# The first loads in three transfers, the router bias among the constants, the broadcast rows behind the expert weights

## The chip, the cores and the metric

The program runs on all 8 cores of one Trainium2 chip, one sequence of the batch on each, with no exchange between them. Each core has a matrix engine (TensorE), three engines for elementwise work (VectorE, ScalarE, GpSimd), a queue that issues transfers (SyncE, SP in the rows) and 16 DMA engines that move bytes between memory and the core. The metric is the device time of the slowest core, in microseconds. Before the change it is 91.04 us (median of three runs, 91.01 to 91.47).

## The reference

For each of 8 sequences of 256 tokens with 256 channels, four blocks follow one another, each as layernorm(x + block(x)):

```
r, i = sigmoid(x Wa^T + ba), sigmoid(x Wx^T + bx)          # block 1: gated recurrence over the tokens
a = exp(-8 softplus(-Lam) r);  h_t = a_t h_(t-1) + sqrt(1 - a_t^2) i_t x_t
h = x down_w + down_b                                       # block 2: 8 experts, two of them a token
logits = x router_w + router_b - cost
out = sum of both choices: gate_k * sum_e expert_e(h masked) + 0.1 shared(h)
out = out up_w + up_b + gelu(x) core_w + core_b
out = (q * decayed sum of k v) / (q . decayed sum of k)     # block 3: linear attention, 16 heads, w_out
hidden = silu(x W1^T) * (x W3^T);  out = fwht(hidden) W2^T  # block 4: Walsh-Hadamard transform ahead of W2
```

Of block 2 the change touches where `router_b` comes from, and when `up_b` and `core_b` arrive. Of block 1 it touches how x and the gate weights Wa and Wx arrive. Of block 4 it matters that W2 is itself put through Hadamard steps on VectorE (the butterflies) while block 2 runs.

## The kernel before

Each core treats its 256 tokens as two halves of 128. Each engine has one list of instructions, written out by hand, and goes through it strictly in order; engines wait for one another by semaphores. The order of the work is that of these lists.

All weights lie in one wide tile `w` of 128 partitions (`weights_sb`), of which each transfer fills a range of columns. SyncE issues the loads in the order of lines 242 to 261: the vectors of biases (15 KB), the first half of Wa, x of half 0, the second half of Wa, Wx, x of half 1, the constants (identity, Hadamard matrix, some small rows, 268 KB), the second biases of the experts, and then the large weights. Each transfer has a semaphore, and its reader waits for it.

The names that matter:
- `gate_products` (L270) on TensorE makes the gates of block 1 for half h and gate g; it waits for x and for its weights.
- `turn_y` (L328) on TensorE transposes the sum of state and x of one half; for half 1 it stands ahead of `second(0, 4)` and of the core product (`core`, L417).
- `router_bias` (L1113) on VectorE subtracts the experts' costs from the router bias and waits for `rows_loaded` and `cst_loaded`. The rows are one line of 520 numbers (up_b, core_b, router_b), read once for each of the 128 partitions by one transfer (L255).
- `copy(x1_t[0], ...)` (L865, called in L1136) brings the transposed x1 out of PSUM. The down projection (L340), the logits and the experts of half 0 read it.
- `butterflies(0, 0)` (L1070, called in L1140) is the first Hadamard step on W2; it waits for `w2_loaded`, the landing of W2's 1024 KB.
- `output_bias` (L1237) on GpSimd adds up_b and core_b and waits for `rows_loaded`.

The part of VectorE's list that the prediction speaks of:

```
            router_bias()
            copy(x1_t[0], x1_turn[0], x1_copied[0])
            step_input(1)
            routing(0, 0)
            scans(1)
            butterflies(0, 0)
            states(1)
```

Behind it come the rest of the routing of half 0 and the experts' sums.

## Time and profile before

| | us |
|---|---|
| median of three runs | 91.04 |
| profiled execution | 90.8 |
| its span, slowest core (core 7) | 89.0 |
| spans of the 8 cores | 86.0 to 89.0 |
| TensorE busy on core 7 | 76.8 (86%) |
| VectorE busy | 58.9 (66%) |
| ScalarE busy | 45.2 (51%) |
| chain that ended last: TensorE | 54% |
| chain that ended last: VectorE | 16% |
| chain that ended last: transfers | 15% |

The span runs from a core's first instruction to its last; the profiled execution's own time is 1.8 us more. Busy shares are averages over stages that are limited by different things, so they only say where to look. The chain is followed back from the last instruction, at each step to what released it; its shares say on what the end waited. Moments in the rows are in us from the start of the span.

### The profile page before, as it was taken

Reading aid. Unit: us, or ns where it says so; the run is one execution under the profiler, and the core shown is the slowest. Engines: PE = TensorE matmul, PEld = TensorE weight load, DVE = VectorE, ACT = ScalarE, POOL = GpSimd, SP = SyncE. Lnnn points to the kernel's source line nnn. Section 1 sums busy time; section 2 is a strip of 40 time slices with the busy share of each in tenths; the row PEclk is TensorE's granted clock in tenths of the full one; section 3 lists DMA queues with packets and bytes.
Section 4 is the critical chain, followed back from the end, with each engine's and each line's share of the span. In section 5 each row is a group of like instructions: output and inputs, shape, how many; then the busy total and the mean of one; then the engine's idle time right before and its main releaser. Section 6 shows DMA issues by size and latency. Waiting matters only on the chain.

```text
span 89.0 us, 1580 instructions; the slowest of 8 cores (86.0 to 89.0 us)
## 1 busy us (share of the span) xinstructions
PE 76.8 (86%) x544; PEld 69.6 (78%) x544; DVE 58.9 (66%) x202; ACT 45.2 (51%) x122; POOL 12.4 (14%) x25
## 2 busy tenths in 40 slices
PE   5387999916979799998998989999999999999920
PEld 2086999906969699997898769899998879999900
DVE  0662573905989989695999778179797832529650
ACT  6692999282736376799970610464313242212720
POOL 7700001303000390002000212020003010001100
PEclk9999999999999999999999999999999999999997
DMA  0889999999999991000000000000000000000101
GB/s 7 152 180 231 288 312 263 117 304 327 337 315 331 361 401 55 0 7 0 0 0 0 0 0 0 7 4 0 0 0 0 0 0 7 0 0 0 59 0 59
DMA packets 3161, 9.18 MB, mean 103 GB/s; under 512 B 457, under 2 KB 1490, under 8 KB 2642
## 3 DMA queue, kind: packets, MB, share of 16 engines
q1 hardware_dynamic: 3154, 9.09, 34.6%
q8 instruction: 4, 0.07, 0.3%
q14 instruction: 3, 0.02, 0.1%
HBM read 8.83 MB, written 0.26 MB: 102 GB/s over the span
## 4 chain that ended last, share of the span: by engine, by line
PE 54%; DVE 16%; DMA 15%; SPq 6%; issue 4%; POOL 1%; ACT 1%; DVEq 0%; POOLq 0%
PE bank L493 16%; DMA rows_sb<-in_rows 15%; PE bank L505 8%; PE bank L406 7%; PE bank L381 6%; SPq L237 4%; PE bank L447 3%; DVE w_sums L1079 3%; PE bank L480 2%; PE bank L424 2%; PE bank L337 2%; PE bank L295 2%; PE bank L344 1%; PE bank L467 1%; PE bank L353 1%
## 5 line engine op out<-in xcount | busy, mean ns | idle before, releaser
L493 PE MATMUL bank<-x_turned,weights_sb 128*128 128x128 f32 x128 | 16.0, 276 | 0.0
L493 PEld LDWEIGHTS bank<-x_turned,weights_sb 128*128 128x128 f32 x128 | 15.5, 192 | 0.4 <-ACT x_turned L653 0.2
L713 ACT ACTIVATE expert_hidden<-bank,vectors_sb 128x128 f32<-128x128 f32 x42 | 12.7, 374 | 4.4 <-PE bank L381 4.1
L406 PE MATMUL bank<-weights_sb,expert_hidden 128*128 128x128 f32 x80 | 12.2, 280 | 0.5 <-ACT expert_hidden L713 0.4
L381 PE MATMUL bank<-gelu_h,weights_sb 128*128 128x128 f32 x84 | 11.8, 277 | 0.0
L406 PEld LDWEIGHTS bank<-weights_sb,expert_hidden 128*128 128x128 f32 x80 | 10.5, 191 | 1.3 <-ACT expert_hidden L713 0.7
L381 PEld LDWEIGHTS bank<-gelu_h,weights_sb 128*128 128x128 f32 x84 | 10.8, 192 | 0.3 <-ACT gelu_h L704 0.2
L279 PEld LDWEIGHTS bank<-x_turned,weights_sb 128*128 128x128 f32 x32 | 7.0, 330 | 4.3 <-DMA x_turned<-in_x_t 3.5
L741 ACT ACTIVATE expert_hidden<-bank 128x128 f32<-128x128 f32 x16 | 4.3, 275 | 10.9 <-PE bank L493 10.8
L279 PE MATMUL bank<-x_turned,weights_sb 128*128 128x128 f32 x32 | 7.5, 430 | 2.4 <-DMA x_turned<-in_x_t 1.9
L1226 POOL TENSOR_TENSOR ln_rstd<-ln_rstd,neg_half 128x1 f32<-128x1 f32 x7 | 4.0, 567 | 38.4 <-DVE ln_rstd L893 38.4
L1020 DVE SCALAR_TENSOR_TENSOR expert_hidden<-expert_hidden,bank 128x128 f32<-128x128 f32 x16 | 4.5, 280 | 7.3 <-ACT expert_hidden L741 7.3
L505 PE MATMUL bank<-weights_sb,expert_hidden 128*128 128x256 f32 x32 | 8.6, 380 | 0.0
L447 PE MATMUL bank<-x_turned,weights_sb 128*128 128x128 f32 x48 | 6.0, 277 | 0.1
L447 PEld LDWEIGHTS bank<-x_turned,weights_sb 128*128 128x128 f32 x48 | 5.6, 192 | 0.3 <-DVE x_turned L867 0.3
L505 PEld LDWEIGHTS bank<-weights_sb,expert_hidden 128*128 128x128 f32 x32 | 5.5, 191 | 0.5
L964 DVE SCALAR_TENSOR_TENSOR mixture<-bank,gates_tok,mixture 128x128 f32<-128x128 f32 x14 | 4.8, 346 | 1.3 <-PE bank L406 1.0
L657 ACT ACT_TABLE_LOAD x4 | 5.1, 1283 | 0.8 <-PEq L1313 0.7
L1024 DVE TENSOR_TENSOR expert_hidden<-bank,expert_hidden 128x128 f32<-128x128 f32 x16 | 4.7, 291 | 0.5
L1079 DVE TENSOR_TENSOR w_sums<-weights_sb 128x1024 f32<-128x1024 f32 x4 | 4.8, 1215 | 0.0
L323 PE MATMUL bank<-weights_sb,gelu_of_b_spread 128*128 128x128 f32 x40 | 4.8, 275 | 0.0
L323 PEld LDWEIGHTS bank<-weights_sb,gelu_of_b_spread 128*128 128x128 f32 x40 | 4.6, 192 | 0.0
(153 smaller groups left out, 119.6 us busy)
## 6 DMA issues: line engine op xcount, KB each, us to landing
weights_sb<-in_weights SPq DMA_DIRECT2D x4, 1024.0 KB, 21.4
weights_sb<-in_weights SPq DMA_DIRECT2D x2, 768.0 KB, 12.9
weights_sb<-in_weights SPq DMA_DIRECT2D x2, 512.0 KB, 9.0
weights_sb<-in_weights SPq DMA_DIRECT2D x1, 384.0 KB, 17.3
consts_sb<-in_consts SPq DMA_DIRECT2D x1, 268.0 KB, 6.4
weights_sb<-in_weights SPq DMA_DIRECT2D x1, 264.0 KB, 9.6
rows_sb<-in_rows SPq DMA_DIRECT2D x1, 260.0 KB, 13.1
weights_sb<-in_weights SPq DMA_DIRECT2D x2, 128.0 KB, 3.4
```

The source lines that it names most:

```text
L279: last = pe.matmul(gate_out(h, g, c), w[:, col:col + P], x[:, kt, at(h)], start=kt == 0, stop=kt == CT - 1)
L323: last = pe.matmul(idle_bank[:, 0:L], b1_spread[:].rearrange("p t l -> p (t l)")[:, at_row:at_row + P], w[:, EW2[e] + j * P:EW2[e] + (j + ...
L381: pe.matmul(first_bank[n][:, 0:P], w[:, col:col + P], h_gelu[h][:], start=True, stop=True).then_inc(hid_z[h].sem, 1)
L406: last = pe.matmul(outs[n % 2][:, 0:L], hid[h][:, t, :], w[:, EW2[e] + j * P:EW2[e] + (j + 1) * P], start=j == 0, stop=j == HID[e] // P - 1)
L447: last = pe.matmul(bk[:, c * P:(c + 1) * P], w[:, col:col + P], x2_t[h][:, kt, :], start=kt == 0, stop=kt == CT - 1)
L493: last = pe.matmul(in_ring(h, j)[:, g * P:(g + 1) * P], w[:, col:col + P], x3_t[h][:, kt, :], start=kt == 0, stop=kt == CT - 1)
L505: last = pe.matmul(ff_out[h][:, 0:D], ff_hid[h][:, j, :], w[:, W2 + j * D:W2 + (j + 1) * D], start=j == 0, stop=j == FT - 1)
L657: act.activation(ser[:, 4, 0:1], of[:, :], function).then_inc(table_loaded.sem, 1)
L713: act.activation(hid[h][:, t, :], first_bank[h * NT + t][:, 0:P], ACT.Gelu, bias=b).then_inc(hid_ready[h].sem, 1)
L964: ins = dve.scalar_tensor_tensor(out=mix[h][:], in0=bk, scalar=gate_tok[h][:, ORDER[o]:ORDER[o] + 1], in1=mix[h][:], op0=ALU.mult, op1=ALU ...
L1024: dve.tensor_tensor(ff_hid[h][:, j, :], in_ring(h, j)[:, P:2 * P], ff_t[h][:, j, :], ALU.mult).then_inc(ff_ready[h].sem, 1)
L1079: dve.tensor_tensor(dst[:, :, minus, :], src[:, :, 0, :], src[:, :, 1, :], ALU.subtract if minus else ALU.add).then_inc(butterfly.sem, 1)
```

## The change

The host now lays x of half 0, the gate weights, x of half 1 and the constants side by side in one tensor `start`, and the kernel's wide tile has the same columns in front. Three transfers load them: x of half 0 with the first half of Wa (256 KB), the rest of Wa with Wx (384 KB), x of half 1 with the constants (400 KB). The router bias is a tile of the constants, repeated by the host for every partition. The vectors are loaded by a transfer that ScalarE issues ahead of its first instruction. The transfer of the broadcast rows (now 512 numbers) stands behind the second part of the experts' first weights (`ew1b`, 768 KB), which stood behind W2 before.

```diff
+X0 = _cols(CT * P)
 WA = _cols(CT * D)
+WA_MID = WA + CT * P
 WX = _cols(CT * D)
+X1_COLS = _cols(CT * P)
+CST = _cols(CCOLS)
+START_COLS = _at
 DOWN = _cols(CT * L)
...
-        x = sb("x_turned", [P, CT, seq])
+        x = [w[:, lo:lo + CT * P].rearrange("p (c t) -> p c t", c=CT) for lo in (X0, X1_COLS)]
...
-            sp.dma_start(vec[:], vectors).then_inc(vec_loaded.sem, 16)
-            load(WA, WA + CT * P, wa_loaded[0])
-            load_x(0)
-            load(WA + CT * P, WX, wa_loaded[1])
-            load(WX, DOWN, wx_loaded)
-            load_x(1)
-            sp.dma_start(cst[:], consts).then_inc(cst_loaded.sem, 16)
+            load_start(X0, WA_MID, x0_wa_loaded)
+            load_start(WA_MID, X1_COLS, wa_wx_loaded)
+            load_start(X1_COLS, START_COLS, x1_cst_loaded)
...
             load(EW2_END, EW1_MID, ew1a_loaded)
+            load(EW1_MID, EW1_END, ew1b_loaded)
             sp.dma_start(row[:], rows.partition_broadcast(P)).then_inc(rows_loaded.sem, 16)
             load(W2, W2_END, w2_loaded)
-            load(EW1_MID, EW1_END, ew1b_loaded)
             load(EW1_END, UP_END, core_loaded)
...
+            act.dma_start(vec[:], vectors).then_inc(vec_loaded.sem, 16)
             act.wait_ge(setup_pool.sem, setup_pool.nth(0))
...
             def router_bias():
-                dve.wait_ge(rows_loaded.sem, 16)
-                dve.wait_ge(cst_loaded.sem, 16)
-                link(dve.tensor_tensor(bias_r[:, :], row[:, 2 * D:2 * D + E], cst[:, C_COST:C_COST + E], ALU.subtract))
+                dve.wait_ge(x1_cst_loaded.sem, 16)
+                link(dve.tensor_tensor(bias_r[:, :], cst[:, C_BIAS:C_BIAS + E], cst[:, C_COST:C_COST + E], ALU.subtract))
```

SyncE's list at the start, before; `in_x_t` is x with channels in front, `in_b_rows` the second biases of the experts:

```order
L242 DMA vectors_sb<-in_vectors 128x30
L237 DMA weights_sb<-in_weights 128x256
L240 DMA x_turned<-in_x_t 128x2x128
L237 DMA weights_sb<-in_weights 128x256
L237 DMA weights_sb<-in_weights 128x512
L240 DMA x_turned<-in_x_t 128x2x128
L248 DMA consts_sb<-in_consts 128x536
L250 DMA bias_part<-in_b_rows 9x128
```

SyncE's list at the start and up to the rows, now; 128x1024 is the first part of the second expert weights:

```order
L244 DMA weights_sb<-in_start 128x512
L244 DMA weights_sb<-in_start 128x768
L244 DMA weights_sb<-in_start 128x800
L253 DMA bias_part<-in_b_rows 9x128
L247 DMA weights_sb<-in_weights 128x1024
```

Seven transfers ahead of the biases have become three, and the one of the vectors has left this list for ScalarE's.

SyncE's list in the middle, before: second expert weights (128x1024, 128x1536), down and router weights (128x528), first part of the first expert weights (128x1024), rows, W2 (128x2048), second part of the first expert weights (128x1536), core weights (128x768):

```order
L237 DMA weights_sb<-in_weights 128x1024
L237 DMA weights_sb<-in_weights 128x1536
L237 DMA weights_sb<-in_weights 128x528
L237 DMA weights_sb<-in_weights 128x1024
L255 DMA rows_sb<-in_rows 128x520
L237 DMA weights_sb<-in_weights 128x2048
L237 DMA weights_sb<-in_weights 128x1536
L237 DMA weights_sb<-in_weights 128x768
```

The same place now:

```order
L247 DMA weights_sb<-in_weights 128x1024
L247 DMA weights_sb<-in_weights 128x1536
L247 DMA weights_sb<-in_weights 128x528
L247 DMA weights_sb<-in_weights 128x1024
L247 DMA weights_sb<-in_weights 128x1536
L259 DMA rows_sb<-in_rows 128x512
L247 DMA weights_sb<-in_weights 128x2048
L247 DMA weights_sb<-in_weights 128x768
```

The 128x1536 of the first expert weights has moved ahead of the rows and of W2; W2 is the third of these three instead of the second. The lists of TensorE, VectorE and GpSimd have the same instructions in the same order.

## Rows read from the trace of the kernel before

**Rows 1.** Cores: span and mean granted TensorE clock.

```profile
core 0: 86.6 us, clock 0.996
...
core 5: 88.9 us, clock 0.992
...
core 7: 89.0 us, clock 0.993
```

**Rows 2.** Chain of waits, core 7: start us, us, what.

```profile
6.79 13.15 DMA rows_sb<-in_rows
...
20.16 0.43 DVE x_turned L867
```

**Rows 3.** Timeline, core 7: start us, us, instruction, [idle before <-releaser].

```profile
19.96 0.17 DVE L1116 TENSOR_TENSOR bias_router<-rows_sb,consts_sb 128x8 f32<-128x8 f32 x1 [2.07 <-DMA rows_sb<-in_rows]
...
20.73 0.68 PE L344 MATMUL bank<-x_turned,weights_sb 128*128 128x128 f32 x4 [2.67 <-DVE x_turned L867]
...
23.35 1.20 DVE L1079 TENSOR_TENSOR w_sums<-weights_sb 128x1024 f32<-128x1024 f32 x1
...
24.46 0.42 DVE L887 TENSOR_TENSOR x_plus_state<-state,x_turned 128x256 f32<-128x256 f32 x1
...
25.01 0.38 PE L331 MATMUL bank<-consts_sb,x_plus_state 128*128 128x128 f32 x2
...
26.37 0.89 PE L424 MATMUL bank<-weights_sb,gelu_x_turned 128*128 128x256 f32 x3 [0.53 <-issue]
```

**Rows 4.** Timeline of VectorE, core 5.

```profile
23.26 1.20 DVE L1079 TENSOR_TENSOR w_sums<-weights_sb 128x1024 f32<-128x1024 f32 x1
```

**Rows 5.** Timeline of VectorE, core 0.

```profile
20.96 1.20 DVE L1079 TENSOR_TENSOR w_sums<-weights_sb 128x1024 f32<-128x1024 f32 x1
```

**Rows 6.** Transfers of cores 7 (two) and 5: count, KB, us to landing.

```profile
consts_sb<-in_consts SPq DMA_DIRECT2D x1, 268.0 KB, 6.4
...
weights_sb<-in_weights SPq DMA_DIRECT2D x1, 768.0 KB, 16.6
...
weights_sb<-in_weights SPq DMA_DIRECT2D x1, 768.0 KB, 17.2
```

**Rows 7.** SyncE's issues, cores 7 (three) and 5: start us, us, transfer.

```profile
0.73 0.38 SPq L242 DMA_DIRECT2D vectors_sb<-in_vectors  x1
1.16 0.42 SPq L237 DMA_DIRECT2D weights_sb<-in_weights  x1
...
8.26 0.68 SPq L237 DMA_DIRECT2D weights_sb<-in_weights  x1
...
8.34 0.70 SPq L237 DMA_DIRECT2D weights_sb<-in_weights  x1
```

**Rows 8.** Stretches, core 7: busy by engine, granted clock, DMA share, GB/s.

```profile
1.50:3.50 2.00, 1.48 (x2) 0.00 (x0) 0.58 (x3) 1.29 (x6) 2.00 (x2) 1.00 0.58 46
3.50:8.00 4.50, 2.63 (x10) 2.34 (x11) 2.80 (x17) 3.54 (x6) 0.46 (x4) 1.00 0.91 218
13.00:15.00 2.00, 2.00 (x21) 2.00 (x20) 0.90 (x3) 1.98 (x7) 0.00 (x0) 1.00 1.01 273
16.00:18.00 2.00, 2.00 (x19) 1.81 (x17) 1.73 (x6) 0.12 (x2) 0.68 (x1) 1.00 0.98 114
```

**Rows 9.** The page's GB/s in 40 equal slices of the span.

```profile
GB/s 7 152 180 231 288 312 263 117 304 327 337 315 331 361 401 55 0 7 0 0 0 0 0 0 0 7 4 0 0 0 0 0 0 7 0 0 0 59 0 59
```

**Rows 10.** Timeline of ScalarE, core 7.

```profile
2.87 0.20 ACT L747 ACTIVATE softplus_work<-vectors_sb 128x2 f32<-128x2 f32 x1 [0.65 <-DMA vectors_sb<-in_vectors]
```

**Rows 11.** Landing of the broadcast rows by their tile, cores 7 and 0.

```profile
DMA to landing us min/median/max: 13.1/13.1/13.1
...
DMA to landing us min/median/max: 10.9/10.9/10.9
```

**Rows 12.** Timeline of TensorE, core 7: gate products, and products with the first biases.

```profile
7.45 5.45 PE L279 MATMUL bank<-x_turned,weights_sb 128*128 128x128 f32 x24 [0.51 <-DMA weights_sb<-in_weights]
...
12.96 2.17 PE L323 MATMUL bank<-weights_sb,gelu_of_b_spread 128*128 128x128 f32 x18
```

More of the change, by code:

```diff
@@ L39 @@
 COST = [1e-7 * 2 * L * h for h in HID]
+HEADS = D // HEAD
+C_ID, C_HAD, C_ROWS = 0, P, 2 * P
+C_HEAD = 3 * P
+C_REV = C_HEAD + P + HEADS // 2
+C_COST = C_REV + E
+C_BIAS = C_COST + E
+CCOLS = C_BIAS + E
 _at = 0
@@ L82, with program @@
 VCOLS = V_DEC + CT
-HEADS = D // HEAD
-C_ID, C_HAD, C_ROWS = 0, P, 2 * P
-C_HEAD = 3 * P
-C_REV = C_HEAD + P + HEADS // 2
-C_COST = C_REV + E
-CCOLS = C_COST + E
-def program(nc, x_in, weights, vectors, rows, b2_rows, consts, out):
+def program(nc, start, weights, vectors, rows, b2_rows, out):
     f32 = mybir.dt.float32
     ALU, ACT, AX = mybir.AluOpType, mybir.ActivationFunctionType, mybir.AxisListType
-    seq = x_in.shape[1]
-    assert seq == HALVES * P
+    seq = HALVES * P
+    assert tuple(out.shape) == (seq, D)
     with ExitStack() as ctx:
@@ L271, in gate_products @@
                 if g == 0:
-                    pe.wait_ge(x_loaded[h].sem, 16)
-                base, loaded, signal = ((WA, wa_loaded, r_z), (WX, [wx_loaded], i_z))[g]
+                    loaded = x1_cst_loaded if h else x0_wa_loaded
+                    pe.wait_ge(loaded.sem, 16)
+                base, signal = ((WA, r_z), (WX, i_z))[g]
                 for c in range(CT):
-                    if h == 0 and c < len(loaded):
-                        pe.wait_ge(loaded[c].sem, 16)
+                    if h == 0 and g == 0 and c == 1:
+                        pe.wait_ge(wa_wx_loaded.sem, 16)
                     for kt in range(CT):
                         col = base + (c * CT + kt) * P
-                        last = pe.matmul(gate_out(h, g, c), w[:, col:col + P], x[:, kt, at(h)],
+                        last = pe.matmul(gate_out(h, g, c), w[:, col:col + P], x[h][:, kt, :],
                                          start=kt == 0, stop=kt == CT - 1)
@@ L312, in idle @@
                 if lo == 0:
-                    pe.wait_ge(cst_loaded.sem, 16)
+                    pe.wait_ge(x1_cst_loaded.sem, 16)
                     pe.wait_ge(b2_loaded.sem, b2_loaded.nth())
@@ L886, in states @@
                 dve.wait_ge(scanned[h].sem, scanned[h].nth(CT - 1))
-                dve.tensor_tensor(y[:, :, at(h)], state[:, :, at(h)], x[:, :, at(h)], ALU.add).then_inc(y_ready[h].sem, 1)
+                dve.tensor_tensor(y[:, :, at(h)], state[:, :, at(h)], x[h], ALU.add).then_inc(y_ready[h].sem, 1)
             def ln_variance(i, h, src, ready):
@@ L1285, in rows_first @@
         return a.reshape(k // P, P, n).transpose(1, 0, 2).reshape(P, -1)
-    parts = [g[n].T[:, c * P:(c + 1) * P] for n in ("L0_attn_Wa", "L0_attn_Wx") for c in range(CT)]
-    parts += [g["L0_ffn_down_w"], g["L0_ffn_router_w"], g["L0_ffn_shared_w1"], g["L0_ffn_shared_w2"],
+    gates = [rows_first(g[n].T[:, c * P:(c + 1) * P]) for n in ("L0_attn_Wa", "L0_attn_Wx") for c in range(CT)]
+    parts = [g["L0_ffn_down_w"], g["L0_ffn_router_w"], g["L0_ffn_shared_w1"], g["L0_ffn_shared_w2"],
              g["L1_ffn_W2"].T]
@@ L1297 @@
     vectors = np.concatenate([a.reshape(-1, P).T for a in cols], axis=1)
-    rows = np.concatenate([g["L0_ffn_up_b"], g["L0_ffn_core_b"], g["L0_ffn_router_b"]])
+    rows = np.concatenate([g["L0_ffn_up_b"], g["L0_ffn_core_b"]])
     had = np.array([[1.0]])
@@ L1305 @@
     head[np.arange(P), HEADS // 2 + np.arange(P) // HEAD] = 1.0
-    consts = np.concatenate([np.eye(P), had / (2 * FF ** 0.5), bias_sum, head, np.tile(np.arange(E, 0, -1.0), (P, 1)), np.tile(np.array(COST), (P, 1))],
+    consts = np.concatenate([np.eye(P), had / (2 * FF ** 0.5), bias_sum, head, np.tile(np.arange(E, 0, -1.0), (P, 1)), np.tile(np.array(COST), (P, 1)), np.tile(g["L0_ffn_router_b"], (P, 1))],
                             axis=1).astype(np.float32)
     b2_rows = np.stack([g[f"L0_ffn_e{e}_b2"] for e in range(E)] + [g["L0_ffn_shared_b2"]])
-    same = {"weights": weights, "vectors": vectors, "rows": rows, "b2_rows": b2_rows, "consts": consts}
+    same = {"weights": weights, "vectors": vectors, "rows": rows, "b2_rows": b2_rows}
     same = {n: np.ascontiguousarray(a) for n, a in same.items()}
-    maps = [{"in_x_t": np.ascontiguousarray(x[b].T)} | {"in_" + n: a for n, a in same.items()} for b in range(batch)]
+    x_cols = [[rows_first(x[b, h * P:(h + 1) * P].T) for h in range(HALVES)] for b in range(batch)]
+    maps = [{"in_start": np.concatenate([x_cols[b][0], *gates, x_cols[b][1], consts], axis=1)} | {"in_" + n: a for n, a in same.items()} for b in range(batch)]
     nc = bacc.Bacc("TRN2", target_bir_lowering=False, num_devices=1)
```

22 lines of the change are left out of this document (11 added, 11 removed).

## The prediction

> **What bounds the kernel now.** I read the times of the cores first, then the chain of waits, then VectorE's and TensorE's instructions around the longest link of the chain, then the DMA landings and the rate of the stream. The reader is to see three things.
>
> First, the kernel's time is that of cores 5 and 7, 88.9 and 89.0 us, while core 0 needs 86.6 [rows 1]. The profiled execution took 90.8 us, so 1.8 us lie outside the span.
>
> Second, the chain on core 7 holds one long link, 13.15 us of the transfer of the broadcast rows (the output biases and, in its last 8 columns, the router bias); VectorE's copy of x1 follows it at 20.16 [rows 2]. What waits is L1116, the subtraction that makes the router bias: 2.07 us, on VectorE, with the copy of x1 behind it [rows 3]. Behind that copy stand the down projection, the logits and all experts of the first half.
>
> Third, the first butterfly of W2 (L1079) starts at 23.35 on core 7, 23.26 on core 5, 20.96 on core 0 [rows 3 to 5]. From there to the end of the span it is 65.65, 65.64 and 65.64 us [rows 1]: VectorE's place at this instruction fixes the end, on an early core as on a late one. So the question is when VectorE passes the first butterfly; I call that moment T, and the time is T + 65.65 + 1.8.
>
> T is the later of two: VectorE's own arrival, and the landing of W2's megabyte, for which L1079 waits. Behind it on VectorE are the sum of state and x (24.46), then the rest of the routing; TensorE's transposes of that sum (25.01) stand in front of the core product [rows 3].
>
> **The wait that goes.** The router bias now comes with the constants, whose transfer landed 6.4 us after an early issue [rows 6] and is now the third of all; L1116 comes long after, so its 2.07 us go. The subtraction itself (0.17 us) stays. Arrival is then at most 23.35 - 2.07 = 21.3. Any start of the gates that comes earlier would bring it further down. That matters only if W2 is there.
>
> **The transfers that move.** All loads run through one stream that is full: the DMA share is 0.91 to 1.01 in each stretch that I read from 3.5 us on [rows 8]. A load therefore lands when the bytes ahead of it are through, and the order decides. Before, the order was rows, W2, second part of the first expert weights (768 KB). Now it is that second part, rows, W2. W2 has become the last of the three, so it lands where the 768 KB landed: issue 8.26 + 16.6 = 24.9 on core 7, 8.34 + 17.2 = 25.5 on core 5 [rows 6, 7], less what the start of the stream gains. The bytes are the same but for 32 B a partition.
>
> **What the start gains.** Seven transfers become three in front and one of 15 KB on ScalarE's queue.
> - Issue: the first large transfer is issued at 0.73 instead of 1.16 [rows 7], 0.43 us.
> - Ramp: 1.5 to 3.5 us moves at 46 GB/s, 92 KB in thousands; I keep it and shift it to end at 3.07 [rows 8].
> - Rate: before the second group, 15 + 4 x 128 + 256 + 268 + 4.5 = 1055.5 KB, 1081 thousand bytes, must pass. (sizes from the shapes in the code) At 218 GB/s [rows 8] the 989 after the ramp take 4.54 us, to 8.04. Now it is 15 + 256 + 384 + 400 + 4.5 KB, 1085 thousand bytes, the 993 after the ramp at 218 to 401 GB/s: to 7.62 or to 5.55. So the gain lies between 0.4 us (the rate as it was) and 2.5 (the best slice of the whole execution, 401 GB/s, where a partition gets 8 KB in one piece) [rows 9]. The new pieces are 2 to 3.2 KB, and the row nearest to these is 13 to 15 us, 273 GB/s, where pieces of 2 to 6 KB pass: 3.64 us, to 6.71, a gain of 1.33. I take 1.3.
>
> The Trainium skill (DMA: Bandwidth & Descriptors, Rules for kernel authors) would have many small transfers made one, since each has a fixed cost, about 2 us by its section on the anatomy of a DMA. Four fewer would give some 8 us by that, if they stood one behind the other. The trace does not agree: the share of the DMA engines is 0.91 while the small ones run [rows 8], so these costs lie beside one another.
>
> **The sum.** W2 lands at 24.9 - 1.3 = 23.6 on core 7 and 25.5 - 1.3 = 24.2 on core 5. Arrival is at most 21.3, so W2 sets T on these cores, and the slowest core counts: T = 24.2 against 23.35, 0.85 us later. 24.2 + 65.65 + 1.8 = 91.65, and I say 91.6. The sum goes from the profiled execution's 90.8, 0.24 under the median of 91.04; I add nothing for that, as it is inside the spread of the runs.
>
> **Edits costed at nothing.**
> - The vectors on ScalarE's queue: ScalarE starts its setup at 2.87, when they land, after 0.65 us of waiting [rows 10]. The issue should take ScalarE the 0.38 us that it takes SyncE [rows 7], which that wait hides. A later landing delays the gates, but 2.9 us of VectorE's wait for W2 (24.2 - 21.3) cover it; without that cover each microsecond would be one.
> - The rows later: GpSimd's sum of the two output biases (L1239) waits for them too, and behind it stands the second half's first reciprocal root, needed only after that half's transposes (25.01 before, later now) [rows 3]. Rows land ahead of W2, so this wait ends before the one on W2; without that cover it would cost what it lasts longer than T + 1.7.
> - The 768 KB earlier, and core weights earlier by 1.3: TensorE's wait of 0.53 us ahead of the core product (26.37) goes [rows 3], but it is off VectorE's path: the tail is 65.64 to 65.65 on three cores, so I count nothing.
> - x as two contiguous tiles instead of one strided: same sizes for the same engines, 0.
>
> **Rivals.**
> 1. The rows are quick on all cores in their new shape and place. Their landing takes 13.1 us from issue on core 7 and 10.9 on core 0 [rows 11], and 16 to 18 us moves only 114 GB/s on core 7 [rows 8]: a slow patch of 2.2 us, which core 0 has not. Why is not shown, so 2048 B rows in another tensor may miss it. For it: core 0 shows that the same broadcast can be quick. Against it: the transfer is still one row read 128 times on the same core. T = 24.2 - 2.2 = 22.0, and 89.4 us. Chance 0.20.
> 2. The start gains its upper bound: T = 25.5 - 2.5 = 23.0, 90.4 us. For it: 16 queues with fewer and longer pieces. Against it: 401 GB/s stands in one slice alone [rows 9]. Chance 0.12.
> 3. The two trade evenly: the start gains about 2.1 us, T = 23.4, 90.8 us. Chance 0.12.
> 4. Slower still: the start gains only the issue time, 0.4. T = 25.1, 92.5 us. It decides where the 218 GB/s of the early stretch belong to the memory at that time and not to the small pieces. Chance 0.06. The Trainium skill (DMA: Bandwidth & Descriptors, Issuing engines are not separate DMA queues) speaks for this one: transfers from any engine share the same 16 DMA engines, and issuing from another saves only issue time. The full share in rows 8 agrees.
>
> A further price on the slow side: TensorE will stand still longer ahead of the transposes. Early on it runs 24 gate matmuls in 5.45 us, 227 ns each, and later 18 in 2.17, 121 ns [rows 12], about half the rate, though the granted clock of both stretches reads 1.00, the level of 2.4 GHz [rows 8]; after the pause of 2.67 us before 20.73 four took 0.68 us, 170 ns each, nearer to the quick ones [rows 3]. A pause of 4 us is in no row. Were it slow again for the 1.4 us between the transposes and the core product [rows 3], some 1.2 us would be lost there, beside VectorE's routing; I leave this in the upper end.
>
> **How the numbers follow.** The forecast (W2's wait takes the place of the rows') has 0.50, with its own range 90.9 to 92.4: start gains from 2.0 to 0.5. A measurement tells about 0.5% (0.45 us) from no change, so slower is above 91.5 and faster under 90.6. Of the forecast's 0.50, 0.38 lie above 91.5 and 0.12 within. Slower: 0.38 + 0.06 = 0.44. Same: 0.12 + 0.12 = 0.24. Faster: 0.20 + 0.12 = 0.32. The range of 8 in 10 runs from rival 1 to rival 4, 89.4 to 92.5.
>
> **What would show it.** Right: no wait ahead of the router bias; a wait of 2 to 4 us ahead of L1079's first butterfly, released by weights_sb on the late cores; TensorE waiting ahead of the transposes of the second half; the span still 65.6 us after that butterfly. The first pieces of the second expert weights landing 1.3 us earlier show the start's gain. Wrong: W2 landing before 22.5 us on every core, or a span after the butterfly that is shorter by more than 0.3 us, which would mean that TensorE's head start counts.

## The result and the profile after

The changed kernel takes 92.9 us (median of 4 runs, 92.32 to 93.23) against 91.03 us (90.93 to 91.47) for the kernel before in the same comparison. The ratio is 1.019, with a 95% interval of 1.0128 to 1.0251: slower, as forecast, but above the forecast's 91.6 and above its range of 89.4 to 92.5. (Medians here and below are over all runs of a kernel; ratios leave out disturbed runs, and kernels are compared by their ratios.)

The profiled execution took 93.23 us. The cores that end last are now 1, 3 and 7, and core 1 has the lowest clock:

```profile
core 0: 86.9 us, clock 1.000
core 1: 91.4 us, clock 0.955
...
core 3: 90.5 us, clock 0.981
...
core 7: 90.3 us, clock 0.996
```

The chain on core 1 has again one long link. In [rows 2] it was the broadcast rows; now it is W2, from its issue to its landing (columns: start us, us, what):

```profile
7.73 16.97 DMA weights_sb<-in_weights
24.73 1.23 DVE w_sums L1084
```

The timelines of VectorE and TensorE on core 1 answer to [rows 3] (L1084 is L1079 of before, L335 is L331, L428 is L424):

```profile
17.41 0.16 DVE L1120 TENSOR_TENSOR bias_router<-weights_sb 128x8 f32<-128x8 f32 x1
...
24.73 1.23 DVE L1084 TENSOR_TENSOR w_sums<-weights_sb 128x1024 f32<-128x1024 f32 x1 [3.69 <-DMA weights_sb<-in_weights]
...
26.34 0.69 PE L335 MATMUL bank<-weights_sb,x_plus_state 128*128 128x128 f32 x2 [3.26 <-DVE x_plus_state L892]
...
27.68 1.91 PE L428 MATMUL bank<-weights_sb,gelu_x_turned 128*128 128x256 f32 x4
```

The reader is to see four things. The router bias is made at 17.41 with no wait in its row, where it waited 2.07 us until 19.96. The first butterfly, T, is at 24.73, behind a wait of 3.69 us for W2; it was 23.35 on the slowest core. TensorE stood still for 3.26 us ahead of the transposes. And the core product behind them (L428) took 1.91 us for four matmuls, where the same four took 1.10 in the chain of before. The last point is new. The stretches of core 1 show why, and those of core 7, with as long a pause, show that it needn't be so:

```profile
core 1: us, PE busy (x) PEld busy (x) DVE busy (x) ACT busy (x) POOL busy (x), PEclk, DMA share, GB/s
24.00:26.00 2.00, 0.00 (x0) 0.00 (x0) 1.27 (x2) 0.00 (x0) 0.00 (x0) 0.78 1.04 355
26.00:28.00 2.00, 1.66 (x7) 1.66 (x8) 1.76 (x12) 0.00 (x0) 0.00 (x0) 0.50 0.96 348
28.00:30.00 2.00, 2.00 (x7) 1.64 (x7) 1.90 (x7) 0.46 (x2) 0.00 (x0) 0.50 0.96 352
30.00:32.00 2.00, 2.00 (x12) 2.00 (x11) 1.72 (x8) 1.10 (x3) 0.24 (x1) 0.51 0.93 393
```

```profile
core 7: us, PE busy (x) PEld busy (x) DVE busy (x) ACT busy (x) POOL busy (x), PEclk, DMA share, GB/s
26.00:28.00 2.00, 1.70 (x12) 1.60 (x13) 1.75 (x12) 0.00 (x0) 0.00 (x0) 1.00 0.98 344
28.00:30.00 2.00, 1.49 (x14) 1.30 (x12) 1.90 (x7) 1.34 (x5) 0.00 (x0) 1.00 1.04 360
```

The clock is the eighth column. On core 1 TensorE was granted 0.50 (its level of 1.2 GHz) from 26 to 32 us; on core 7, after a pause of 3.30 us, 1.00 (2.4 GHz). Nor is a fall always paid for. Core 3 stood still for 3.02 us and its clock fell too, but it was back at 1.00 by 30 us:

```profile
24.82 1.22 DVE L1084 TENSOR_TENSOR w_sums<-weights_sb 128x1024 f32<-128x1024 f32 x1 [3.44 <-DMA weights_sb<-in_weights]
```

```profile
26.00:28.00 2.00, 1.56 (x7) 1.56 (x8) 1.79 (x12) 0.00 (x0) 0.00 (x0) 0.50 1.00 344
28.00:30.00 2.00, 2.00 (x10) 1.68 (x10) 1.87 (x7) 0.60 (x3) 0.00 (x0) 0.65 0.94 324
30.00:32.00 2.00, 2.00 (x19) 1.86 (x17) 1.84 (x8) 1.63 (x6) 0.15 (x1) 1.00 1.02 430
```

Its way from T to the end is 90.5 - 24.82 = 65.7 us, no longer than before; core 4, with a fall of the same kind, has 65.7 as well. So it is the longer stretch at 0.50 that goes with a longer way. From T to the end of the span core 1 needed 91.4 - 24.73 = 66.7 us and core 7 90.3 - 24.68 = 65.6, T of core 7 being read from the same row of its timeline. So the 2.4 us by which the profiled execution is longer than that of before are 1.4 of a later T (24.73 - 23.35) and 1.0 of a longer way from there.

Where did the earlier start go? The same core, 7, in the same stretches, before and after; two of the stretches of before are in [rows 8] (46 and 218 GB/s). Last column: GB/s.

```profile
8.00:16.00 8.00, 8.00 (x54) 8.00 (x53) 3.90 (x11) 7.22 (x14) 0.54 (x1) 1.00 0.96 275
16.00:22.00 6.00, 3.31 (x28) 2.91 (x27) 2.85 (x10) 2.48 (x6) 1.40 (x2) 1.00 0.99 251
```

After:

```profile
1.50:3.50 2.00, 1.48 (x2) 0.00 (x0) 0.00 (x0) 1.14 (x2) 2.00 (x2) 1.00 0.66 158
3.50:8.00 4.50, 2.69 (x11) 2.39 (x12) 2.50 (x17) 3.59 (x8) 0.43 (x4) 1.00 1.00 196
8.00:16.00 8.00, 8.00 (x60) 8.00 (x60) 5.18 (x16) 7.70 (x16) 0.76 (x2) 1.00 1.01 312
16.00:22.00 6.00, 4.86 (x36) 4.08 (x36) 3.22 (x11) 3.67 (x12) 0.93 (x2) 1.00 0.98 217
```

By 16 us core 7 had moved 46 x 2 + 218 x 4.5 + 275 x 8 = 3273 thousand bytes before and 158 x 2 + 196 x 4.5 + 312 x 8 = 3694 after. It is 421 ahead, 1.3 us at its rate of 324 to 332 GB/s from 22 us on. From 16 to 22 us it moved 1506 before and 1302 after: half of the lead is lost while the broadcast rows pass. W2 landed at 24.7, 0.2 us ahead of the 24.9 at which the 768 KB had landed there; the half of the lead that was left would make 0.7, and that difference stays open. On cores 1 and 3, like core 7 late in both executions, W2 landed less than 0.1 us ahead. Core 0, quick in both, lost nothing: 355 GB/s from 16 to 22 us before and 376 after, and W2 landed at 21.3, 2.0 us ahead of the 768 KB before. Its rate from 8 to 16 us was 313 both times, so that the rise from 275 to 312 on core 7 comes from the start is not shown.

### The profile page after: what moved, and what is told of

Same layout as the page of the kernel before. It is cut to its first block, busy times and chain, and to the rows that moved or that the text cites. A ratio compares the mean times of both kernels' runs of the same rounds, so it can differ in the third digit from the quotient of the medians.

```text
span 91.4 us, 1575 instructions; the slowest of 8 cores (86.9 to 91.4 us)
## 1 busy us (share of the span) xinstructions
PE 78.3 (86%) x544; PEld 71.1 (78%) x544; DVE 58.5 (64%) x202; ACT 45.4 (50%) x122; POOL 12.4 (14%) x25
## 4 chain that ended last, share of the span: by engine, by line
PE 51%; DMA 19%; DVE 16%; SPq 7%; issue 3%; POOL 1%; ACT 0%; DVEq 0%; POOLq 0%
DMA weights_sb<-in_weights 19%; PE bank L497 16%; PE bank L509 8%; PE bank L410 6%; PE bank L385 5%; SPq L247 4%; DVE w_sums L1084 4%; PE bank L451 3%; PE bank L428 3%; PE bank L484 2%; PE bank L341 2%; PE bank L299 2%; SPq L244 1%; SPq L259 1%; PE bank L471 1%
## 5 line engine op out<-in xcount | busy, mean ns | idle before, releaser
L497 PE MATMUL bank<-x_turned,weights_sb 128*128 128x128 f32 x128 | 16.0, 276 | 0.0
L497 PEld LDWEIGHTS bank<-x_turned,weights_sb 128*128 128x128 f32 x128 | 15.5, 192 | 0.4 <-ACT x_turned L657 0.2
L385 PE MATMUL bank<-gelu_h,weights_sb 128*128 128x128 f32 x84 | 12.7, 291 | 0.3 <-ACT gelu_h L708 0.3
L410 PE MATMUL bank<-weights_sb,expert_hidden 128*128 128x128 f32 x80 | 12.8, 293 | 0.1
L385 PEld LDWEIGHTS bank<-gelu_h,weights_sb 128*128 128x128 f32 x84 | 11.8, 207 | 0.7 <-ACT gelu_h L708 0.5
L410 PEld LDWEIGHTS bank<-weights_sb,expert_hidden 128*128 128x128 f32 x80 | 11.3, 206 | 0.5 <-issue 0.2
L283 PEld LDWEIGHTS bank<-weights_sb 128*128 128x128 f32 x32 | 6.3, 300 | 4.6 <-DMA weights_sb<-in_start 4.6
L283 PE MATMUL bank<-weights_sb 128*128 128x128 f32 x32 | 6.7, 395 | 2.8 <-DMA weights_sb<-in_start 2.8
L1084 DVE TENSOR_TENSOR w_sums<-weights_sb 128x1024 f32<-128x1024 f32 x4 | 4.8, 1221 | 3.7 <-DMA weights_sb<-in_weights 3.7
L451 PE MATMUL bank<-x_turned,weights_sb 128*128 128x128 f32 x48 | 6.0, 277 | 0.1
L451 PEld LDWEIGHTS bank<-x_turned,weights_sb 128*128 128x128 f32 x48 | 5.6, 192 | 0.3 <-DVE x_turned L872 0.3
L509 PEld LDWEIGHTS bank<-weights_sb,expert_hidden 128*128 128x128 f32 x32 | 5.5, 191 | 0.5
```

What stands on the lines that cost most here:

```text
L283: last = pe.matmul(gate_out(h, g, c), w[:, col:col + P], x[h][:, kt, :], start=kt == 0, stop=kt == CT - 1)
L385: pe.matmul(first_bank[n][:, 0:P], w[:, col:col + P], h_gelu[h][:], start=True, stop=True).then_inc(hid_z[h].sem, 1)
L410: last = pe.matmul(outs[n % 2][:, 0:L], hid[h][:, t, :], w[:, EW2[e] + j * P:EW2[e] + (j + 1) * P], start=j == 0, stop=j == HID[e] // P - 1)
L451: last = pe.matmul(bk[:, c * P:(c + 1) * P], w[:, col:col + P], x2_t[h][:, kt, :], start=kt == 0, stop=kt == CT - 1)
L497: last = pe.matmul(in_ring(h, j)[:, g * P:(g + 1) * P], w[:, col:col + P], x3_t[h][:, kt, :], start=kt == 0, stop=kt == CT - 1)
L509: last = pe.matmul(ff_out[h][:, 0:D], ff_hid[h][:, j, :], w[:, W2 + j * D:W2 + (j + 1) * D], start=j == 0, stop=j == FT - 1)
```

## The experiments

Each run was timed beside the kernel before. T is the first butterfly, K the start of the core product, both from the timelines of all eight cores of the profiled execution; of T, K and the span the table gives the latest core, which need not be the same one.

| kernel | T | K | span | time | ratio to before, 95% |
|---|---|---|---|---|---|
| before | 23.4 | 26.7 | 89.0 | 91.03 | 1 |
| after | 24.8 | 27.8 | 91.4 | 92.9 | 1.019 (1.0128 to 1.0251) |
| e6, after, vectors on SyncE | 25.2 | 28.2 | 91.5 | 93.02 | 1.021 (1.013 to 1.029) |
| e4, after, TensorE kept busy | 24.5 | 27.3 | 90.2 | 92.0 | 1.011 (1.007 to 1.014) |
| e1, after, loads in the old order | 22.0 | 26.1 | 89.3 | 91.29 | 0.993 (0.987 to 0.999) |
| e2, after, W2 first | 20.6 | 26.2 | 89.5 | 91.51 | 0.993 (0.987 to 0.999) |
| e3, after, rows repeated by host | 23.1 | 25.4 | 88.7 | 90.48 | 0.994 (0.990 to 0.998) |
| e5, before, only the router bias moved | 23.0 | 27.2 | 89.8 | 92.47 | 1.012 (1.002 to 1.022) |
| e13, e5 with TensorE kept busy | 22.8 | 27.6 | 89.4 | 90.71 | 0.999 (0.996 to 1.002) |
| e9, before, rows repeated by host | 21.8 | 25.6 | 87.5 | 89.83 | 0.985 (0.978 to 0.992) |
| e11, e5 and e9 together | 21.6 | 24.9 | 87.2 | 89.57 | 0.987 (0.980 to 0.995) |
| e8, e3 with core weights early, vectors on SyncE | 21.4 | 24.0 | 87.4 | 89.32 | 0.983 (0.977 to 0.988) |
| e10, e8 with the vectors on ScalarE | 21.3 | 23.9 | 87.4 | 89.19 | 0.983 (0.976 to 0.990) |
| e12, after, broadcast rows last | 21.2 | 23.9 | 86.9 | 89.30 | 0.982 (0.976 to 0.989) |

The theory at the outset was the prediction's: the span ends 65.6 us after T, plus what a fallen clock costs. The rivals were that the start or the queue of the vectors decides, or that the memory is slow in that stretch whatever is read.

**e1, the old order of the three loads.** Rows, W2, 768 KB, in the changed kernel:

```diff
-            load(EW1_MID, EW1_END, ew1b_loaded)
             sp.dma_start(row[:], rows.partition_broadcast(P)).then_inc(rows_loaded.sem, 16)
             load(W2, W2_END, w2_loaded)
+            load(EW1_MID, EW1_END, ew1b_loaded)
             load(EW1_END, UP_END, core_loaded)
```

> The changed kernel with the order of before in the middle: rows, W2, then the 768 KB of first expert weights. Theory A (the end follows the moment T at which VectorE passes the first butterfly, and T is now W2's landing): W2 lands about 2.3 us earlier than the 24.7 of the changed kernel, near 22.4, against an arrival of VectorE of 20 to 22; T = 22.4, 22.4 + 65.65 + 1.8 = 89.9 us (89.3 to 90.5), and the pause of TensorE ahead of the transposes shrinks under 2 us, so no core shows a granted clock of 0.50. Rival B (the loss comes from the start: late vectors, three transfers): stays at 92 us or above, since the start is untouched.

Measured 91.29 us, a ratio of 0.993. T fell to 22.0 at the latest, and with it the loss of the change went; the order of the loads is therefore what made it slower. But the gain is 0.6 us by the ratio, where the theory gave 1.1. In the profiled execution cores 1, 2 and 6 end 67.0 to 67.9 us after T, not 65.6. The first butterfly and the core product of core 2, whose span is 89.1:

```profile
21.19 1.23 DVE L1084 TENSOR_TENSOR w_sums<-weights_sb 128x1024 f32<-128x1024 f32 x1 [1.11 <-DMA weights_sb<-in_weights]
...
25.70 2.04 PE L428 MATMUL bank<-weights_sb,gelu_x_turned 128*128 128x256 f32 x4 [2.01 <-issue]
```

TensorE waits 2.01 us ahead of the core product, and from 26 to 28 us its granted clock is 0.50, which the expectation had excluded.

**e2, W2 ahead of everything else.** W2, 768 KB, rows:

```diff
+            load(W2, W2_END, w2_loaded)
             load(EW1_MID, EW1_END, ew1b_loaded)
             sp.dma_start(row[:], rows.partition_broadcast(P)).then_inc(rows_loaded.sem, 16)
-            load(W2, W2_END, w2_loaded)
             load(EW1_END, UP_END, core_loaded)
```

> The changed kernel with W2 ahead of the 768 KB and of the rows. Theory A: W2 lands near 19.5, ahead of VectorE on every core, so T is VectorE's own arrival, 19.7 to 21.9 in the changed kernel's trace; the slowest core gives 21.7 + 65.65 + 1.8 = 89.1 us (88.5 to 89.7). The rows then land near 24, which only GpSimd waits for. Rival B (the start): 92 us or above. Rival D (the later rows or expert weights become the next wait): T as in A, but a tail behind the butterfly that is longer than 65.9 us.

Measured 91.51 us, and the theory of T alone fell here: the way from T is 66.1 to 69.5 us, as rival D had it. Core 4 shows it best, since its clock stayed at 1.000: its line of the cores, its first butterfly and its core product.

```profile
core 4: 87.0 us, clock 1.000
```

```profile
19.70 1.20 DVE L1084 TENSOR_TENSOR w_sums<-weights_sb 128x1024 f32<-128x1024 f32 x1
...
25.25 1.10 PE L428 MATMUL bank<-weights_sb,gelu_x_turned 128*128 128x256 f32 x4 [2.76 <-issue]
```

T is 19.70, with no wait, yet the span ends 67.3 us later. TensorE waited 2.76 us ahead of the core product. The profile puts that wait down to "issue"; the product's semaphores are those of its input, of its bank and of the core weights, and the core weights landed at 25.2. From this start it is 87.0 - 25.25 = 61.8 us to the end. There is a second limit, then: **the span is the larger of T + 65.6 and K + 61.7**, as long as the clock holds. The two slowest cores, 0 and 6, end 63.3 and 63.4 us after K: behind the wait for the core weights their clock fell to 0.50. The second limit is in the kernel before too. There, core 2 has T at 20.84 and K at 24.85, after a wait of 1.32 us, and a span of 86.6: 65.8 and 61.7.

**e3, the rows repeated by the host.** The rows come as 128 rows of 2 KB; the order is that of the change.

```diff
-            sp.dma_start(row[:], rows.partition_broadcast(P)).then_inc(rows_loaded.sem, 16)
+            sp.dma_start(row[:], rows).then_inc(rows_loaded.sem, 16)
...
-    rows = np.concatenate([g["L0_ffn_up_b"], g["L0_ffn_core_b"]])
+    rows = np.tile(np.concatenate([g["L0_ffn_up_b"], g["L0_ffn_core_b"]]), (P, 1))
```

> The changed kernel with the rows repeated by the host for every partition, so that the transfer reads 256 KB of different addresses instead of one row 128 times; the order stays. Theory A with the hot row: the slow patch of about 2.2 us that one core of each pair shows is gone, W2 lands at 21 to 22.3 on all cores, T near 22.2, 89.6 us (89.0 to 90.3), and the two cores of a pair end within 1 us of one another. Rival (the patch is contention of the two streams of a pair at that time, not the one row): W2 still lands 2 us later on one core of each pair, 91.5 us or above.

Measured 90.48 us, 0.9 more than the theory's time. T now lies between 21.1 and 23.1 on all cores, no longer on two levels, and the way from T is 65.6 to 65.7 on all of them. VectorE still waits 1.1 to 1.9 us for W2, which is still last. On the latest core 23.1 + 65.6 give its span of 88.7, so the theory's way from T held, and what it had wrong is the landing of W2, too early by as much. The two cores of a pair were to end within 1 us of one another; cores 2 and 3 end 2.0 us apart, and why stays open here.

**e4, TensorE kept busy ahead of the transposes.** Four matmuls without use in the pause:

```diff
+            keep_warm(4)
             turn_y(1)
```

> The changed kernel with four idle matmuls of 512 columns (the warm-up form of the kernel's start) on TensorE ahead of the transposes of the second half, some 3.4 us of work in its pause. Theory A: T stays near 24.8; no core shows a granted clock of 0.50 behind the pause, and the tail is 65.65 us on all cores: 92.2 us, against 92.9. If the fall of the clock costs nothing: no change, 92.9. If it is most of the loss: 91.5 or below.

Measured 92.0 us. Core 0, one of the two last: the added matmuls, the transposes behind them, and a stretch (clock in the eighth column):

```profile
22.14 3.61 PE L290 MATMUL bank<-warm 128*128 128x512 f32 x8
26.03 0.44 PE L335 MATMUL bank<-weights_sb,x_plus_state 128*128 128x128 f32 x2 [0.28 <-DVE x_plus_state L893]
```

```profile
26.00:28.00 2.00, 1.97 (x14) 1.87 (x14) 1.72 (x13) 0.00 (x0) 0.00 (x0) 1.00 1.00 365
```

The clock holds, the transposes take 0.44 us instead of 0.69, and the span is 90.2 with T at 24.42: 65.8. Between the two kernels lie 0.9 us by the medians (92.9 and 92.0) and 0.7 by the ratios: about that much is what the fallen clock cost the change, and no more, since the latest T of this execution is also 0.3 us earlier. The rest, T, is as late as in the change. Not all cores end 65.65 us after T, as was expected: on 2, 4 and 7, where W2 came early, the added matmuls push K back and the span is K + 61.7.

**e5, the router bias alone.** The kernel before; the bias comes with the constants and the wait for the rows goes. The rows lose 8 columns and the constants gain them; no other load, queue or order is changed.

```diff
             def router_bias():
-                dve.wait_ge(rows_loaded.sem, 16)
                 dve.wait_ge(cst_loaded.sem, 16)
-                link(dve.tensor_tensor(bias_r[:, :], row[:, 2 * D:2 * D + E], cst[:, C_COST:C_COST + E], ALU.subtract))
+                link(dve.tensor_tensor(bias_r[:, :], cst[:, C_BIAS:C_BIAS + E], cst[:, C_COST:C_COST + E], ALU.subtract))
```

> The kernel before with one part of the change: the router bias comes with the constants and its wait for the rows is gone; three DMAs, order of the loads and queues are as before. Two bounds on a core's span have come out of the runs so far: T (first butterfly) + 65.6, and the start of the core product, which cannot come before the core weights land, + 61.8 where TensorE's clock holds and + 63.3 where it was at 0.50 behind a pause. Theory A (both bounds, the stream of loads unmoved): on the slow cores T becomes W2's landing, 22.0 to 23.0 (before: 22.2 to 23.4), core weights land at 25.8 to 26.6 as before, so span 88.1 to 88.6 with the clock held, time 89.9 to 90.6; up to 91.3 if TensorE's pause ahead of the core product (now 1 to 2 us longer) brings the clock down. Rival B (T alone, no second bound): T falls by 0.4 to 0.8, time 90.3 at the most and never over. Rival C (the router bias was no limit at all): 91.1 as before.

Measured 92.47 us, above every theory's number: taking a wait away and nothing else made the kernel slower by 1.2% (0.2 to 2.2). Two of its cores, their core products, and a stretch of each:

```profile
core 1: 89.8 us, clock 0.972
...
core 4: 88.9 us, clock 1.000
```

Core 1:

```profile
26.43 1.67 PE L425 MATMUL bank<-weights_sb,gelu_x_turned 128*128 128x256 f32 x4 [1.48 <-issue]
```

```profile
26.00:28.00 2.00, 1.57 (x5) 1.31 (x6) 1.89 (x6) 0.46 (x2) 0.00 (x0) 0.70 0.92 320
28.00:30.00 2.00, 2.00 (x11) 2.00 (x10) 1.24 (x6) 1.11 (x3) 0.52 (x1) 0.50 0.96 328
```

Core 4:

```profile
27.23 1.10 PE L425 MATMUL bank<-weights_sb,gelu_x_turned 128*128 128x256 f32 x4 [1.75 <-issue]
```

```profile
26.00:28.00 2.00, 0.77 (x4) 0.72 (x5) 1.88 (x7) 0.46 (x2) 0.00 (x0) 1.00 0.99 345
```

T came earlier (23.0 at the latest), but the core weights come no earlier (27.1 at the latest, 26.6 before), so VectorE's and TensorE's work is done sooner and TensorE stands still longer ahead of the core product. On core 4 the clock holds and the span is K + 61.7; on core 1 it falls to 0.50 and the span is 89.8 - 26.43 = 63.4 after K. The other cores end at 88.9 or earlier, where the kernel before ends at 89.0. So K in the place of T is why nothing was gained, and the loss should be the clock's alone; e13 tests that.

**e13, e5 with TensorE kept busy there.** Four matmuls without use behind the other waits of the core product, ahead of that for its weights:

```diff
-                pe.wait_ge(core_loaded.sem, 16)
-
                 freed, i = (k_ready[0], 0) if h else (route[0], 0)
                 pe.wait_ge(freed.sem, freed.nth(i))
+                if h == 0:
+                    for _ in range(4):
+                        pe.matmul(upto[:, 0:D], warm[:].broadcast_to([P, P]), warm[:].broadcast_to([P, D]), start=True, stop=True)
+                pe.wait_ge(core_loaded.sem, 16)
```

> The kernel before with the router bias with the constants (92.47 us, slower than before), and four matmuls without use ahead of the core product, where TensorE waited for the core weights for 1.5 to 1.9 us on the slow cores. Theory A (the loss of that kernel is TensorE's clock falling behind this wait: core product + 63.4 instead of + 61.8): granted clock near 1.00 from 24 to 32 us, every core at core product + 61.8 or T + 65.6, slowest span 88.6 to 89.2, time 90.5 to 91.0. Rival B (the late core weights themselves are the loss, the clock adds nothing): 92.0 to 92.5 as without the matmuls. Rival C: the matmuls delay the core product of the quick cores by more than the wait, 91.5.

Measured 90.71 us, in the band of theory A, the clock. Core 3, the last one (span 89.4):

```profile
25.12 1.91 PE L424 MATMUL bank<-warm 128*128 128x256 f32 x8
27.55 1.13 PE L427 MATMUL bank<-weights_sb,gelu_x_turned 128*128 128x256 f32 x4 [0.53 <-DMA weights_sb<-in_weights]
```

```profile
26.00:28.00 2.00, 1.47 (x7) 0.98 (x6) 1.88 (x7) 0.46 (x2) 0.00 (x0) 1.00 0.96 332
```

K is later than in e5, 27.55, and yet the kernel is faster by 1.2 us, going by the two ratios (1.012 and 0.999). Here the profile names the releaser, the transfer of weights. All eight cores end 61.6 to 61.9 us after K.

**e9, the kernel before with the rows repeated by the host.** The edit of e3, made in the kernel before (2080 bytes a partition, with the router bias).

> The kernel before with one thing changed: the rows come repeated by the host, 2080 bytes for each partition, instead of one row read 128 times. Theory A (the broadcast is slow on one core of each pair and the stream behind it, W2, expert and core weights, is late by that much there): no slow core any more; rows land at 17 to 18, T 20.4 to 21.5 on all eight cores, core weights 23.6 to 24.8, spans 86.0 to 87.1, time 88.9. Rival B (the memory is slow there at that time, whatever is read): every second core stays 2 us late, T 22.2 to 23.4, time 91.1.

Measured 89.83 us, a ratio of 0.985. On core 7 the router bias has no wait any more, and the stream keeps its rate where it fell to 251 GB/s:

```profile
17.29 0.69 DVE L1116 TENSOR_TENSOR bias_router<-rows_sb,consts_sb 128x8 f32<-128x8 f32 x1
```

```profile
16.00:22.00 6.00, 4.93 (x39) 4.34 (x38) 4.75 (x13) 3.85 (x12) 1.46 (x2) 1.00 0.98 323
```

All spans lie between 86.8 and 87.5. So it is the broadcast that is slow, not the memory at that time: rival B fell.

**e11, e5 and e9 together.** The edits of both in one kernel.

> The kernel before with two edits: the router bias with the constants, and the rows repeated by the host. Theory A (the bias with the constants costs time only where the broadcast makes the core weights late, so that TensorE stands still ahead of the core product): T is VectorE's arrival, 20.5 to 21.8, core weights 24.0 to 25.5, spans 86.5 to 87.5, time 89.3 to 89.9, like the kernel before with the repeated rows alone (89.83). Rival B (the early router bias does harm by itself): 90.8 or more, 1.2 % over that kernel, as it was over the kernel before.

Measured 89.57 us, not to be told from e9. Without the slow broadcast the early router bias does no harm, and no good either: in e9 the rows are there before VectorE comes (but for 0.2 us on core 2).

**e6, the vectors back on SyncE's queue.**

```diff
+            sp.dma_start(vec[:], vectors).then_inc(vec_loaded.sem, 16)
             load_start(X0, WA_MID, x0_wa_loaded)
...
-            act.dma_start(vec[:], vectors).then_inc(vec_loaded.sem, 16)
```

> The changed kernel with the vectors issued first on SyncE, as before, instead of on ScalarE's queue. Theory A (W2 behind the expert weights and the broadcast sets T; the queue of the vectors sets nothing at the end): the first tanh of the gate is back near 6.4 from 7.6, W2 lands 24.5 to 25.0 on the slow cores, time 92.5 to 93.0. Rival B (the vectors late on the second queue are what delays the recurrence and the end): arrival of VectorE at the butterfly earlier by 1.2, and the time falls to 91.7 or lower.

Measured 93.02 us, as the changed kernel (92.9). On core 1 ScalarE's first use of the vectors in the changed kernel, and then in this one:

```profile
4.09 0.20 ACT L752 ACTIVATE softplus_work<-vectors_sb 128x2 f32<-128x2 f32 x1 [1.43 <-DMA vectors_sb<-in_vectors]
```

```profile
2.84 0.20 ACT L752 ACTIVATE softplus_work<-vectors_sb 128x2 f32<-128x2 f32 x1 [0.62 <-DMA vectors_sb<-in_vectors]
```

On ScalarE's queue the vectors come 1.25 us later (and the first tanh of the gate starts at 7.59 instead of 6.34), and the wait for W2 hides it. The Trainium skill (DMA: Bandwidth & Descriptors, Issuing engines are not separate DMA queues) says that transfers started by different engines run on the same DMA engines and that a second issuer saves only issue time; the two times agree.

**e8 and e10, the order of need.** Rows repeated by the host, and four loads in another order; e8 has the vectors first on SyncE, e10 as the change has them.

```diff
-            load(EW1_MID, EW1_END, ew1b_loaded)
-            sp.dma_start(row[:], rows.partition_broadcast(P)).then_inc(rows_loaded.sem, 16)
             load(W2, W2_END, w2_loaded)
             load(EW1_END, UP_END, core_loaded)
+            load(EW1_MID, EW1_END, ew1b_loaded)
+            sp.dma_start(row[:], rows).then_inc(rows_loaded.sem, 16)
```

> The changed kernel with the vectors first on SyncE, the rows repeated by the host, and the loads in the order of need as the trace shows it: W2, core weights, second half of the expert weights, rows. Theory A (a span is the larger of T + 65.6 and core product + 61.8): T is VectorE's own arrival, 19.8 to 20.9, core weights land near 21.5, expert weights at 23.5 to 24.4 just as their first product comes, spans 85.6 to 86.8, time 87.5 to 88.6, faster than before by about 3 %. Rival B (the stream only moves the wait: TensorE stops at the first product of the late expert weights and its clock falls): spans 87 to 88.5 on some cores, time 89 to 90.3. Rival C (T and the loads set nothing here, another chain does): 90.5 or more, no better than with the rows repeated alone.

> The changed kernel, vectors on ScalarE's queue as it has them, with the rows repeated by the host and the loads in the order W2, core weights, second half of the expert weights, rows. Theory A (the start of the three DMAs is 0.4 us earlier than with the vectors ahead of them, and T is now VectorE's own arrival): T 20.0 to 21.0, spans 85.7 to 86.8, time 88.4 to 88.9, against 89.3 with the vectors first on SyncE. Rival B (the vectors, late on ScalarE's queue, cost as much as the start gains): 89.3, no different.

Measured 89.32 and 89.19 us. VectorE no longer waits for W2, nor TensorE for the core weights. e8 is above the time expected, as T is VectorE's own arrival at 20.7 to 21.4, not at 19.8 to 20.9. Also its spans lie 65.8 to 66.3 us after T and over 63 after K, up to 0.7 us above both limits at a clock that held: a third limit is close behind, and what sets it stays open. e10 has cores with T at 19.6, but its last ones are at 21.1 and 21.3, so its time is that of e8: what the vectors' queue gives is not to be told from nothing. The spread goes with that of the second start transfer: the four cores whose second group of gate products starts at 6.1 us or later are the four with T above 20.5. On cores 0 and 1 of e10 it starts 1.8 us apart:

```profile
7.07 2.29 PE L283 MATMUL bank<-weights_sb 128*128 128x128 f32 x9 [1.96 <-DMA weights_sb<-in_start]
```

```profile
5.31 4.02 PE L283 MATMUL bank<-weights_sb 128*128 128x128 f32 x16 [0.54 <-DMA weights_sb<-in_start]
```

**e12, the broadcast rows last.** The changed kernel, its own broadcast, only the order of four loads:

```diff
-            load(EW1_MID, EW1_END, ew1b_loaded)
-            sp.dma_start(row[:], rows.partition_broadcast(P)).then_inc(rows_loaded.sem, 16)
             load(W2, W2_END, w2_loaded)
             load(EW1_END, UP_END, core_loaded)
+            load(EW1_MID, EW1_END, ew1b_loaded)
+            sp.dma_start(row[:], rows.partition_broadcast(P)).then_inc(rows_loaded.sem, 16)
```

> The changed kernel with one edit, the order of four loads: W2, core weights, second half of the expert weights, and the broadcast rows behind them, as one row read 128 times. Theory A (the broadcast is as slow as ever on one core of each pair, but now nothing that is due soon stands behind it): rows still spread over some 3 us on four cores and land at 24 to 27, T 19.8 to 21.5 on all eight cores, spans 85.7 to 87.0, time 88.2 to 89.0. Rival B (half of the cores stay late because the memory is slow for them in that stretch): T or core weights 2 us late on four cores, time 90 or more. Rival C (GpSimd needs the rows by then and the second normalisation waits): GpSimd's sum of the rows ends behind 27.5 on the slow cores and the span grows by as much, 89.5.

Measured 89.30 us, a ratio of 0.982 (0.976 to 0.989), 0.3 above the time expected: faster than the kernel before, and faster than the changed kernel (1.019) by the order of four loads alone, with no further work for the host. GpSimd's sum of the rows on cores 0 and 1 shows that the broadcast is as uneven as ever, and the first butterfly on core 0 that it doesn't matter now:

```profile
25.83 0.81 POOL L1243 TENSOR_TENSOR bias_up_core<-rows_sb 128x256 f32<-128x256 f32 x1 [9.15 <-DMA rows_sb<-in_rows]
```

```profile
23.01 0.72 POOL L1243 TENSOR_TENSOR bias_up_core<-rows_sb 128x256 f32<-128x256 f32 x1 [7.67 <-DMA rows_sb<-in_rows]
```

```profile
21.05 1.20 DVE L1084 TENSOR_TENSOR w_sums<-weights_sb 128x1024 f32<-128x1024 f32 x1
```

## Why the prediction was right in its direction and wrong in its size

- **The wait that goes: right, and worth less than nothing alone.** The router bias lost its 2.07 us, and arrival was 21.0 on core 1, under the 21.3 given. e5 shows the part by itself: 1.2% slower.
- **W2 takes the rows' place: right.** The wait of 3.69 us ahead of the first butterfly is inside the 2 to 4 us named, its releaser is W2, and e1 takes the loss away by the old order.
- **What the start gains: this step failed, by 0.5 us in the sum and by 1.1 us on core 7.** It put 1.3 us between the old landing of the 768 KB and the new one of W2 (24.2 on the slowest core). On cores 1, 3 and 7, late in both executions, that gain was 0.05 to 0.2 us, and T was 24.73 and 24.82 on cores 1 and 3. The sum missed by no more than 0.5 through luck: core 5, from whose 25.5 it was formed, was a quick core this time. The start does gain 1.3 us up to 16 us on core 7, though not where it was sought: the stretch from 3.5 to 8 us went from 218 to 196 GB/s in spite of larger pieces, so that rate was not that of the small pieces, as rival 4, with its chance of 0.06, had it. The gain is in the ramp (46 to 158) and from 8 to 16 us (275 to 312). The step carried it to W2 in full, through a stretch that it had itself read as slow on this core, and there half of it went (251 to 217 GB/s).
- **The sign and the price of the start.** The sign that the prediction gave, the first pieces of the second expert weights 1.3 us earlier, did not come: they landed 0.9 us earlier on core 7, 0.1 on core 1, and 0.5 later on core 3. That the start is worth something in time is what e5 and e1 speak for, which differ by it and the vectors' queue: ratios of 1.012 and 0.993. The fixed cost of some 2 us per transfer, which the prediction took from the Trainium skill (DMA: Bandwidth & Descriptors, the anatomy of a DMA), is given there for transfers issued by GpSimd; those here are issued by SyncE and ScalarE.
- **The 65.65 us from T to the end: failed, by 1.0 us on core 1.** It held on cores 3, 4 and 7 (65.6 to 65.7). The price was in the text, some 1.2 us for TensorE running slow after a long pause, but as a remark for the upper end, not as a term, and rival 4's 92.5 was formed without it. The trace shows 1.0 us, and e4 gives back 0.7 to 0.9. The cause it named, slow matmuls at a granted clock of 1.00, is not the one found: the granted clock itself fell to 0.50. That the size named is near the one measured is luck. The sum with both sizes is 24.73 + 66.7 + 1.8 = 93.2.
- **T alone fixes the end: too simple.** The 0.53 us ahead of the core product in [rows 3] was counted as nothing, off the path. For this change that held, since W2 made T later. But it was the second limit, close behind: on core 7 before, 26.37 + 61.7 = 88.1 against a span of 89.0. It is why e1, e2 and e5, which bring T down, brought little, and with the clock that falls behind the wait for the core weights, a loss in e5.
- **Edits costed at nothing: right where it was tested.** The vectors' queue (e6), and the rows for GpSimd, whose sum started at 21.48 on core 1, well ahead of W2. The two tiles of x were not run by themselves.
- **Rival 1, rows quick on all cores: did not come.** Four cores still had the slow patch. That it is the broadcast, and what it costs, e9 shows: 1.5% of the kernel before (0.8 to 2.2), some 1.4 us.

That the clock falls on one core after a pause and not on another after one as long, and that it stays low longer on one core than on another, is measured and not explained. Why the broadcast is slow on some cores stays open as well; nothing here was made to tell that.

## What to carry to other kernels

When a wait is removed, look up what the engines behind it will reach sooner, and when that lands: with a full stream of loads, an earlier engine only waits at the next load, and if it is TensorE that waits, the clock may be lost too. Order the loads by the time at which each is first needed, as the trace shows it, and put a slow one that nobody needs soon, like a row read 128 times, behind all that are due. A constant way from some instruction to the end is one limit; check it on every core, as cores with a slightly longer way show the next one.
